# A perceiver kernel on one Trainium2 core: the scores for the block maxima taken in three split passes

## The chip, the cores and the metric

One core of a Trainium2 chip (trn2). The metric is the device time of one execution in microseconds (us), the median of three runs. About 1% (some 14 us) is what a measurement of this kernel tells from no change.

## The reference

The program is two transformer layers over 128 query tokens (`x`, 128 x 512) and a context of 12544 tokens (`ctx`, 12544 x 512). The part that matters here is the cross attention of the second layer, 16 heads of width 32, all 12544 context tokens as keys:

```python
q = _qdq(x) @ _qdq(wq).T + bq
kv = cond @ wkv.T + bkv            # cond is ctx, 12544 x 512
k, v = jnp.split(kv, 2, axis=-1)
attn = softmax(einsum('bnhd,bmhd->bhnm', q, k) / sqrt(32), axis=-1)
o = einsum('bhnm,bmhd->bnhd', attn, v)
out = _qdq(o) @ _qdq(wp).T + bp
```

The softmax over 12544 keys is done in two rounds: the first finds the maximum score of each query and head, the second computes the scores again, takes the exponentials against that maximum and sums the values.

## The kernel before, in words

The five engines run streams of their own and meet at counting semaphores. Everything before the cross attention (first-layer attention, a state space part, a ternary feed-forward) and after it (a causal attention, a mixture of experts) is not touched by the change. In the stages before, TensorE also projects the values of the first 13 blocks ("fill", lines 555 to 575) whenever it would wait.

**Keys and blocks.** The 12544 keys are cut into 25 blocks: 24 of 512 and a last one of 256. A block is handled in quanta. A key quantum `("k", g)` makes the keys of four heads (128 rows, 512 columns); there are four for each block. A value quantum `("v", g)` makes 128 values and exists only from block 13 on, since the earlier ones are done ahead. So blocks 1 to 12 have the quanta k k k k, blocks 13 to 23 have k v k v k v k v, and block 24 has k v k v k k with 256 columns in the key quanta.

**TensorE** (lines 815 to 910). `project_keys` (825) runs 12 matmuls of 128 x 128 by 512 columns in fp32r: the context and the weights are both split into an upper and a lower part, and upper x upper, lower weight x upper, upper x lower are summed in one PSUM bank (4 to 7 in turn). `scores(b, g)` (L843 to L847) multiplies the queries of four heads with the keys of the block: four matmuls, one for each head, each on 32 of the array's rows (row tile j) and into its own bank (0 to 3), in plain f32. In the profile each of the 400 f32 matmuls of L846 stands as two, so x800. The order is written out by hand: after key quantum (b, g) come the scores of the block before, (b-1, g), then the value quantum if there is one:

```python
for what, g in quanta(b):
    quantum(b, what, g)
    if what == "k":
        scores(b - 1, g)
```

The scores wait until VectorE has taken the maximum of the scores before them (`max_done`), since banks 0 to 3 are all in use. The turned scores of the second round (L857 to L863) start with four fp32r matmuls on 32-row tiles (L857) and go on with 16 f32 matmuls (L862, two instructions each); the weighing of the values is L874.

**ScalarE** copies each projected quantum out of PSUM: keys with the bias added (L1225, into `k_new`), values at L1061. Once in a block, after its second quantum, it writes the upper part of the next block of context (`ctx_high`, L1215, 2048 columns). Strict order.

**GpSimd** writes the lower part of that context block by a subtraction with both inputs in SBUF (L516); the next block's projection waits for it (`ctx_split`).

**VectorE** in this stage only takes the maximum over 512 keys of four heads from PSUM (L1610), 100 times. After the last one it forms the negated maxima (L1612 to L1621), and in the second round adds the weights up (L1628).

**SyncE** (SP) issues all transfers on one queue: context blocks in, keys and values out to HBM (L367, L371), and for the second round back in (`fetch`, L381 and L386). `fetch(0)` and `fetch(1)` are issued when q4 and the last context split are done; behind them in the same stream come the weights of the next layer (in_qa, in_kva, in_qbn, in_qbp, 7.5 MB) and then `fetch(2)`, which waits until the fourth group of turned scores is done (`st_done`).

**Memory.** All of it lies in one SBUF tensor at hand-given offsets. The blocks read back for the second round go to 8192 and 10240 (keys) and 12288 and 14336 (values), its weights to 16384 and 18432.

Of the kernel before, what the change touches and what calls it, by code (L numbers as in the profile page):

```python
# [21 lines left out]
ALU = mybir.AluOpType  # L22
ACT = mybir.ActivationFunctionType
F32 = mybir.dt.float32
# [7 lines left out]
P = 128  # L32
# [15 lines left out]
KB = 512  # L48
BLOCKS = (LK + KB - 1) // KB
# [3 lines left out]
KEYS = [min(KB, LK - b * KB) for b in range(BLOCKS)]  # L53
# [15 lines left out]
L1X_W = dict(raw_k=35584, wq=42752, wp=44800, rows=46848, raw=(10240, 12288))  # L69
L1X_T = dict(wqT=8192, k=(0, 2048), v=(4096, 6144), kb=(8192, 10240), vb=(12288, 14336), p=(16384, 18432),  # L70
             oT=22528, sum=20480, qT=23808, mx=23040)
L1X_R = dict(kh=25344, kl=27392, vh=38528, vl=40576, ch=(29440, 31488), cl=(33536, 35584), mrow=24320, ones=24832,
             mh=24960)
FILL = dict(raw_v=40576, raw=(42624, 43136, 43648), h=(44160, 44672, 45184), l=(45696, 46208, 46720),
# [58 lines left out]
def build(nc, A, out):  # L133
    with ExitStack() as st:
# [3 lines left out]
        def sem(name):  # L138
            return st.enter_context(nc.semaphore(name))
# [5 lines left out]
        def half_tensor(name, off, *shape):  # L145
            return nc.alloc_sbuf_tensor_at(name, [P, *shape], F32R, offset=base + 4 * off)

        r = L1X_R
# [5 lines left out]
        ctx_l = [half_tensor("ctx_l_a", r["cl"][0], 4, KC, P), half_tensor("ctx_l_b", r["cl"][1], 4, KC, P)]  # L154
        fill_h = [half_tensor(f"fill_h_{k}", o, KC, P) for k, o in enumerate(FILL["h"])]
        fill_l = [half_tensor(f"fill_l_{k}", o, KC, P) for k, o in enumerate(FILL["l"])]
        neg_max_rows = half_tensor("neg_max_rows", r["mrow"], 512)
        ones_r = half_tensor("ones_r", r["ones"], P)
        neg_max_h = half_tensor("neg_max_h", r["mh"], H)
# [13 lines left out]
        pk = st.enter_context(nc.psum_tensor("pk", [P, 8, 512], F32))  # L173
# [25 lines left out]
        k_new = [R(o, 4, KB) for o in L1X_T["k"]]  # L199
# [5 lines left out]
        qT = R(L1X_T["qT"], 4, P)  # L205
# [5 lines left out]
        dve_s = Steps(sem("dve_steps"), DVE_STEPS)  # L211
# [25 lines left out]
        proj_copied = sem("keys_values_copied")  # L237
        k_spilled = [sem("keys_spilled_even"), sem("keys_spilled_odd")]
        v_spilled = [sem("values_spilled_even"), sem("values_spilled_odd")]
        s_done = sem("scores_done")  # L240
        max_done = sem("block_max_done")
        k_back = [sem("keys_loaded_even"), sem("keys_loaded_odd")]
        v_back = [sem("values_loaded_even"), sem("values_loaded_odd")]
# [26 lines left out]
        def copied_after(b, what, g):  # L270
            return first_q[b] + quanta(b).index((what, g)) + 1
# [23 lines left out]
        def _(sp):  # L295
# [77 lines left out]
            def fetch(b):  # L373
                n, nt = KEYS[b], TILES[b]
                if b < 2:
                    sp.wait_ge(*dve_s["q4"])
                    sp.wait_ge(ctx_split, BLOCKS)
                else:
                    sp.wait_ge(st_done, first_t[b - 1])
                sp.wait_ge(k_spilled[b % 2], 16 * (b // 2 + 1))  # L380
                sp.dma_start(k_old[b % 2][:, :, 0:n], k_spill[b, :, :, 0:n]).then_inc(k_back[b % 2], 16)  # L381
                if b >= 2:
                    sp.wait_ge(pv_done, first_t[b - 1])
                if b >= FILLED_BLOCKS:
                    sp.wait_ge(v_spilled[b % 2], 16 * values_spilled_by(b))
                sp.dma_start(v_old[b % 2][:, 0:nt, :], v_spill[b, :, 0:nt, :]).then_inc(v_back[b % 2], 16)  # L386
# [16 lines left out]
            for b in range(2, BLOCKS):  # L403
# [7 lines left out]
                if b in (7, 9, 11, 13):  # L411
# [5 lines left out]
                    o = 2048 * ((b - 7) // 2)  # L417
# [106 lines left out]
        def _(pe):  # L524
            mm = nc.tensor.matmul
# [58 lines left out]
            for h in range(2):  # L584
                for c in range(KC):
                    m = mm(pk[0:96, 1, h * P:(h + 1) * P], wdq[:, c, h * 96:(h + 1) * 96], xT[:, c, :],
                           start=(c == 0), stop=(c == KC - 1))
# [4 lines left out]
            for h in range(H):  # L592
                for c in range(2):
                    m = mm(bank4(2, h), wuq[:, c, h * P:(h + 1) * P], qc[:, c, :], start=(c == 0), stop=(c == 1))
# [3 lines left out]
            for h in range(H):  # L598
                b = (6 + h // 4) % 8
                for c in range(2):  # L600
                    m = mm(pk[:, b, (h % 4) * P:(h % 4 + 1) * P], wqr[:, c, h * P:(h + 1) * P], qc[:, c, :],
                           start=(c == 0), stop=(c == 1))
# [5 lines left out]
            for h in range(H):  # L608
                m = mm(bank4(2, h), wuk[:, h, :], qn[:, h, :], start=True, stop=True)
            m.then_inc(*pe_s.done("q_abs0"))  # L610

            g = R(t["g"], WIN, D)
            pe.wait_ge(gathered, 16 * WIN)
            pe.wait_ge(*dve_s["qr0"])
            for j in range(WIN):
# [6 lines left out]
                for c in range(KC):  # L622
                    m = turn(pk[:, (6 + j) % 8, c * P:(c + 1) * P], g[:, j, c * P:(c + 1) * P])
# [6 lines left out]
            for j in range(3):  # L630
                for c in range(KC):
                    m = mm(pk[:, j, 0:384], wkvc[:, c, :], gT[:, 3 * j:3 * j + 3, c, :],
                           start=(c == 0), stop=(c == KC - 1))
# [5 lines left out]
            for j in range(WIN):  # L639
                m = mm(pk[:, 3 + j // 3, (j % 3) * P:(j % 3 + 1) * P], kcT[:, j, :], R(w["kr"], P), start=True, stop=True)  # L640
# [4 lines left out]
            for j in range(WIN):  # L645
                m = turn(pk[:, j // 3, (j % 3) * P:(j % 3 + 1) * P], kr[:, j, :])
            m.then_inc(*pe_s.done("krT"))
            for b in range(NB):
                m = turn(bank4(3, b, rows=WK), R(t["kcb"], NB, WK)[:, b, :])
# [6 lines left out]
            for b in range(NB):  # L656
                o = pk[:, b // 4, (b % 4) * WK:(b % 4 + 1) * WK]
                mm(o, qa[:, b, :], kcT[:, :, b * TB:(b + 1) * TB], start=True, stop=False)
                m = mm(o, qr[:, b, :], krT[:, :, b * TB:(b + 1) * TB], start=False, stop=True)
# [4 lines left out]
            for b in range(NB):  # L664
                m = turn(bank4(0, b, rows=WK), pr[:, b, :])
# [6 lines left out]
            for b in range(NB):  # L672
                if b == 12:
                    pe.wait_ge(fill_copied, 7)
                m = mm(bank4(4, b), kb[:, b, :], pT[:, b, :], start=True, stop=True)
# [5 lines left out]
            for h in range(H):  # L681
                m = mm(bank4(0, h), wuv[:, h, :], ocT[:, h, :], start=True, stop=True)
# [29 lines left out]
            for h in range(8):  # L712
                r = 64 * (h % 2)
                m = mm(pk[:, h % 2, (h // 2) * P:(h // 2 + 1) * P], qk[r:r + 64, h // 2, :],
                       qk[r:r + 64, 4 + h // 2, :], start=True, stop=True)
# [4 lines left out]
            for h in range(8):  # L720
                m = turn(bank4(0, h), pr[:, h, :])
# [5 lines left out]
            for h in range(8):  # L727
                r = 64 * (h % 2)
                m = mm(pk[r:r + 64, 2, (h // 2) * P:(h // 2 + 1) * P], v[:, h * 64:(h + 1) * 64],
                       pT[:, (h % 2) * 4 + h // 2, :], start=True, stop=True)  # L730
# [22 lines left out]
            for c in range(DC):  # L753
                m = mm(pk[:, 4, 0:P], xp[:, c, 0:P], uc[:, c, :], start=(c == 0), stop=(c == DC - 1))
            m.then_inc(*pe_s.done("dt2"))
            for c in range(DC):
                m = mm(pk[0:32, 5, 0:P], xp[:, c, P:160], uc[:, c, :], start=(c == 0), stop=(c == DC - 1))
# [7 lines left out]
            for s in range(NS):  # L765
                m = mm(bank4(0, s), ident[0:32, s:s + 1].broadcast_to([32, P]), bcT, start=True, stop=True)
# [3 lines left out]
            for s in range(NS):  # L770
                m = mm(bank4(4, s), ident[0:32, NS + s:NS + s + 1].broadcast_to([32, P]), bcT, start=True, stop=True)
# [4 lines left out]
            for c in range(DC):  # L776
# [4 lines left out]
                for s in range(NS):  # L781
                    m = mm(pk[:, c // 4, (c % 4) * P:(c % 4 + 1) * P], ident, hc[:, s, :],  # L782
                           start=(s == 0), stop=(s == NS - 1))
# [23 lines left out]
            for c in range(KC):  # L807
                for m_ in range(KC):
                    m = turn(pk[:, c, m_ * P:(m_ + 1) * P], wq[:, m_, c * P:(c + 1) * P])
            m.then_inc(*pe_s.done("wqT4"))  # L810
            pe.wait_ge(*dve_s["x3"])
            for c in range(KC):
                for m_ in range(KC):
                    m = turn(pk[:, 4 + c, m_ * P:(m_ + 1) * P], wp[:, m_, c * P:(c + 1) * P])
# [23 lines left out]

            def scores(b, g):
                n = KEYS[b]  # L840
                pe.wait_ge(proj_copied, copied_after(b, "k", g))
                if 4 * b + g:
                    pe.wait_ge(max_done, 4 * b + g)  # L843
                for j in range(4):
                    r = slice(32 * j, 32 * j + 32)
                    m = mm(pk[:, j, 0:n], qT[r, g, :], k_new[b % 2][r, g, 0:n], start=True, stop=True)  # L846
                m.then_inc(s_done, 1)  # L847

            def turned_scores(T):
# [54 lines left out]
            for g in range(4):  # L904
                m = turn(pk[:, 4, g * P:(g + 1) * P], xn[:, g * P:(g + 1) * P])
# [153 lines left out]
        def _(act):  # L1059
# [157 lines left out]
            def take(b, what, g):  # L1217
                i = copied_after(b, what, g) - 1
                act.wait_ge(proj_done, i + 1)
                if what == "k":  # L1220
                    if b >= 2 and g == 0:
                        act.wait_ge(k_spilled[b % 2], 16 * (b // 2))
                        act.wait_ge(s_done, 4 * (b - 1))
                    n = KEYS[b]
                    m = nc.scalar.activation(k_new[b % 2][:, g, 0:n], pk[:, 4 + i % 4, 0:n], ACT.Identity,  # L1225
                                             bias=cols[:, 72 + g:73 + g])
                else:
                    if b >= FILLED_BLOCKS + 2 and g == 0:
                        act.wait_ge(v_spilled[b % 2], 16 * values_spilled_by(b - 2))
                    m = copy(v_new[b % 2][:, g, :], pk[:, 4 + i % 4, :])  # L1230
                m.then_inc(proj_copied, 1)

            def weights(T):
                act.wait_ge(st_done, T + 1)
# [66 lines left out]
        def _(dve):  # L1301
# [3 lines left out]
            def link(ins):  # L1305

                n_chain[0] += 1
                ins.then_inc(dve_chain, 1)
                dve.wait_ge(dve_chain, n_chain[0])
# [294 lines left out]
                                 bc(cols[:, 68:72].unsqueeze(2), P, 4, P), ALU.add), "q4")  # L1604
            link(V.memset(xn[:, :], 0.0))
            link(V.memset(ones_r[:, :].bitcast(F32), 1.0))
            for b in range(BLOCKS):
                for g in range(4):
                    dve.wait_ge(s_done, 4 * b + g + 1)
                    V.tensor_reduce(peak[:, b, 4 * g:4 * g + 4], pk[:, 0:4, 0:KEYS[b]], AX, ALU.max).then_inc(max_done, 1)  # L1610
            dve.wait_ge(max_done, 4 * BLOCKS)
# [280 lines left out]
```

## Time and profile before

| what | value |
|---|---|
| time, median of 3 runs | 1444.69 us (1442.62 to 1454.98) |
| the profiled execution, its own time | 1441.48 us |
| its span in the profile | 1439.6 us |
| TensorE, VectorE, ScalarE, GpSimd busy | 1282.5, 761.6, 505.4, 246.2 us |
| mean granted TensorE clock | 0.953 of full speed |
| moved by DMA | 252.88 MB |

The span is the profiled part of one execution; 1.9 us of the execution's own time lie outside it. PE is the matmul stream of TensorE, PEld its weight loads, DVE is VectorE, ACT ScalarE, POOL GpSimd, SP SyncE. "L846" is line 846 of the kernel. `x12` is a count. A row of the timeline has its start, its duration, the engine and line, what is written and read, and in brackets how long the engine had been idle and who released it.

### The profile page before, as it was taken

How to read it: one execution, taken by the hardware profiler on the slowest of the kernel's cores; microseconds unless marked ns; L12 is line 12 of the kernel's file. 1: busy time of each engine (PE TensorE's matmuls, PEld its weight loads, DVE VectorE, ACT ScalarE, POOL GpSimd, SP SyncE). 2: the span in 40 equal slices, each digit the busy share in tenths (PEclk: the TensorE clock that was granted, in tenths of full speed). 3: DMA queues.
4: the chain of work that ended last, by engine and by line, in shares of the span. 5: the costliest groups of instructions: out<-in, count | busy, mean ns of one | idle time of the engine just before them, and what ended most of it. 6: DMA issues, size and time to landing. Idle time of an engine off the chain costs nothing.

```text
span 1439.6 us, 26941 instructions
## 1 busy us (share of the span) xinstructions
PE 1282.5 (89%) x12218; PEld 942.7 (65%) x12218; DVE 761.6 (53%) x566; ACT 505.4 (35%) x700; POOL 246.2 (17%) x109
## 2 busy tenths in 40 slices
PE   4999989998879999999999999878999996868765
PEld 4876777786756666667677677566878775755211
DVE  1634758994645555533333333467989986253101
ACT  0220455772112223222222222156777773012000
POOL 5320215761033222312112111000000000000000
PEclk9999989999989999999999999979999998878988
DMA  9677434343223343332242241396766650552796
GB/s 252 230 306 304 161 110 146 110 132 133 80 88 117 140 153 117 118 144 90 95 168 89 99 150 59 142 367 253 281 237 224 220 188 28 213 222 88 304 418 248
DMA packets 50642, 252.88 MB, mean 176 GB/s; under 512 B 6096, under 2 KB 7632, under 8 KB 27936
## 3 DMA queue, kind: packets, MB, share of 16 engines
q1 hardware_dynamic: 43760, 237.72, 44.4%
q10 hardware_dynamic: 5760, 10.49, 2.1%
q0 software_dynamic: 1008, 2.95, 0.6%
q8 instruction: 96, 1.57, 0.4%
q14 instruction: 18, 0.15, 0.0%
HBM read 199.49 MB, written 51.64 MB: 174 GB/s over the span
## 4 chain that ended last, share of the span: by engine, by line
PE 72%; DVE 9%; issue 8%; DMA 4%; SPq 3%; ACT 1%; POOL 1%; DVEq 0%; POOLq 0%; ACTq 0%
PE pk L825 19%; PE pk L835 9%; PE pk L572 8%; PE pk L846 7%; PE pk L874 5%; PE pk L862 5%; DVE big L1628 5%; PE pk L541 4%; PE pk L549 3%; PE pk L857 2%; PE pk L782 2%; DMA big<-in_uk 2%; SPq L422 2%; DMA big<-in_moe 1%; SPq L425 1%
## 5 line engine op out<-in xcount | busy, mean ns | idle before, releaser
L1610 DVE TENSOR_REDUCE big<-pk 128x4 f32<-128x2048 f32 (+1 forms) x100 | 224.9, 2249 | 293.0 <-PE pk L846 293.0
L1061 ACT ACTIVATE big<-pk 128x512 f32<-128x512 f32 (+4 forms) x134 | 79.0, 602 | 462.4 <-PE pk L835 153.5
L1628 DVE TENSOR_TENSOR big<-big 128x2048 f32<-128x2048 f32 x97 | 222.3, 2292 | 32.3 <-ACT big L1241 20.0
L1225 ACT ACTIVATE big<-pk,cols 128x512 f32<-128x512 f32 (+1 forms) x100 | 67.9, 679 | 240.1 <-PE pk L825 240.1
L492 POOL TENSOR_TENSOR fill_l<-big,fill_h 128x512 fp32r<-128x512 f32 x52 | 107.5, 2077 | 145.0 <-ACT fill_h L1061 145.0
L1241 ACT ACTIVATE big<-pk 128x1536 f32<-128x1536 f32 (+2 forms) x98 | 123.8, 1263 | 0.0
L846 PE MATMUL pk<-big 32*128 32x512 f32 (+1 forms) x800 | 113.9, 639 | 7.7 <-DVE big L1610 7.7
L862 PE MATMUL pk<-big 32*128 32x128 f32 x3136 | 109.9, 274 | 8.4 <-issue 8.4
L862 PEld LDWEIGHTS pk<-big 32*128 32x128 f32 x3136 | 108.4, 190 | 12.8 <-issue 9.0
L874 PE MATMUL pk<-big 128*32 128x128 f32 x3136 | 109.1, 279 | 5.9 <-issue 4.6
L874 PEld LDWEIGHTS pk<-big 128*32 128x32 f32 x3136 | 80.9, 111 | 21.2 <-issue 8.3
L475 POOL TENSOR_TENSOR rstd<-var,mhalf 128x1 f32<-128x1 f32 (+1 forms) x8 | 4.6, 571 | 517.6 <-DVE var L1646 328.9
L516 POOL TENSOR_TENSOR ctx_l_a<-big,ctx_h_a 128x2048 fp32r<-128x2048 f32 (+1 forms) x13 | 57.2, 4397 | 203.7 <-ACT ctx_h_a L1215 203.7
L825 PE MATMUL pk<-ctx_h_a,wk_h 128*128 128x512 f32 (+1 forms) x208 | 83.0, 399 | 8.8 <-POOL ctx_l_a L516 8.8
L572 PE MATMUL pk<-wv_h,fill_h 128*128 128x512 f32 x208 | 85.5, 411 | 4.6 <-POOL fill_l L492 4.6
L1239 ACT ACTIVATE big<-pk 128x512 f32<-128x512 f32 x98 | 58.7, 599 | 82.7 <-PE pk L862 74.8
L516 POOL TENSOR_TENSOR ctx_l_b<-big,ctx_h_b 128x2048 fp32r<-128x2048 f32 x12 | 55.1, 4588 | 180.7 <-ACT ctx_h_b L1215 180.7
L572 PE MATMUL pk<-wv_h,fill_l 128*128 128x512 f32 x208 | 83.9, 403 | 0.0
L572 PE MATMUL pk<-wv_l,fill_h 128*128 128x512 f32 x208 | 83.4, 401 | 0.0
L825 PE MATMUL pk<-ctx_h_a,wk_l 128*128 128x512 f32 (+1 forms) x208 | 80.2, 386 | 0.0
L825 PE MATMUL pk<-ctx_l_a,wk_h 128*128 128x512 f32 (+1 forms) x208 | 79.7, 383 | 0.0
L825 PE MATMUL pk<-ctx_h_b,wk_h 128*128 128x512 f32 x192 | 77.6, 404 | 0.9 <-DVE big L1603 0.9
(310 smaller groups left out, 2124.8 us busy)
## 6 DMA issues: line engine op xcount, KB each, us to landing
big<-in_moe SPq DMA_DIRECT2D x32, 1024.0 KB, 15.9
big<-in_ctxT SPq DMA_DIRECT2D x24, 1024.0 KB, 6.9
k_spill<-big SPq DMA_DIRECT2D x24, 1024.0 KB, 4.6
big<-k_spill SPq DMA_DIRECT2D x24, 1024.0 KB, 4.9
big<-v_spill SPq DMA_DIRECT2D x24, 1024.0 KB, 5.3
big<-in_moe SPq DMA_DIRECT2D x32, 512.0 KB, 17.8
v_spill<-big SPq DMA_DIRECT2D x11, 1024.0 KB, 4.8
v_spill<-big SPq DMA_DIRECT2D x33, 256.0 KB, 3.3
```

What stands on the lines that cost most here:

```text
L492: nc.gpsimd.tensor_tensor(fill_l[i % 3][:, :, :], fill_raw[i % 3], fill_h[i % 3][:, :, :].bitcast(F32), ALU.subtract).then_inc(fill_split, 1)
L516: nc.gpsimd.tensor_tensor(ctx_l[b % 2][:, 0:nt], ctx_raw[b % 2][:, 0:nt], ctx_h[b % 2][:, 0:nt].bitcast(F32), ALU.subtract).then_inc(ctx_s ...
L572: m = mm(pk[:, fill_bank(i), :], x[i % 3][:, k // 3, :], a[:, k // 3, :], start=(k == 0), stop=(k == 3 * KC - 1), skip_group_check=True)
L825: m = mm(pk[:, 4 + i % 4, 0:n], a[:, c, gs], x[b % 2][:, 0:nt, c, :], start=(c == 0 and j == 0), stop=(c == KC - 1 and j == 2))
L835: m = mm(pk[:, 4 + i % 4, :], x[b % 2][:, kt, c, :], a[:, c, :], start=(c == 0 and j == 0), stop=(c == KC - 1 and j == 2))
L846: m = mm(pk[:, j, 0:n], qT[r, g, :], k_new[b % 2][r, g, 0:n], start=True, stop=True)
L862: m = mm(pk[:, (4 * T + j) % 7, g * P:(g + 1) * P], k_old[b % 2][r, g, kt * P:(kt + 1) * P], qT[r, g, :], start=False, stop=(g == 3), skip ...
L874: m = mm(pk[32 * j:32 * j + 32, 7, g * P:(g + 1) * P], v_old[b % 2][:, kt, 32 * h:32 * h + 32], p_T[T % 2][:, j, g * P:(g + 1) * P], start ...
L1061: return nc.scalar.activation(dst, src, ACT.Copy)
L1241: m = nc.scalar.activation(p_T[T % 2][:, 1:1 + n, :], pk[:, b1:b1 + n, :], ACT.Exp, scale=scale)
L1610: V.tensor_reduce(peak[:, b, 4 * g:4 * g + 4], pk[:, 0:4, 0:KEYS[b]], AX, ALU.max).then_inc(max_done, 1)
L1628: V.tensor_tensor(p_sum, p_sum, p_T[T % 2], ALU.add).then_inc(added, 1)
```

## The change

The scores of the first round are taken from split operands in fp32r, in three passes. ScalarE writes the upper part of each key quantum (`key_h`) right after it has copied it out of PSUM, and waits for its own copy first. VectorE writes the lower part (`key_low`, a subtraction with both inputs in SBUF, 128 x 512), for block b+1 ahead of each maximum of block b, and waits for ScalarE's part. The queries are split once, after q4. `scores` waits for `key_split` in place of `proj_copied` and issues 12 matmuls in place of 4: for each of (upper q, upper k), (lower q, upper k), (upper q, lower k) four of them, one on each row tile. The new tensors lie where the second round puts its keys, values and weights, so `fetch(0)` and `fetch(1)` now wait until all 100 scores are done.

```diff
--- before.py
+++ after.py
@@ -69,6 +69,7 @@
 L1X_W = dict(raw_k=35584, wq=42752, wp=44800, rows=46848, raw=(10240, 12288))
 L1X_T = dict(wqT=8192, k=(0, 2048), v=(4096, 6144), kb=(8192, 10240), vb=(12288, 14336), p=(16384, 18432),
              oT=22528, sum=20480, qT=23808, mx=23040)
+L1X_K = dict(h=(14336, 16384), l=(18432, 20480), qh=8192, ql=8704)
 L1X_R = dict(kh=25344, kl=27392, vh=38528, vl=40576, ch=(29440, 31488), cl=(33536, 35584), mrow=24320, ones=24832,
              mh=24960)
 FILL = dict(raw_v=40576, raw=(42624, 43136, 43648), h=(44160, 44672, 45184), l=(45696, 46208, 46720),
@@ -154,6 +155,10 @@
         ctx_l = [half_tensor("ctx_l_a", r["cl"][0], 4, KC, P), half_tensor("ctx_l_b", r["cl"][1], 4, KC, P)]
         fill_h = [half_tensor(f"fill_h_{k}", o, KC, P) for k, o in enumerate(FILL["h"])]
         fill_l = [half_tensor(f"fill_l_{k}", o, KC, P) for k, o in enumerate(FILL["l"])]
+        key_h = [half_tensor(f"key_h_{k}", o, 4, KB) for k, o in enumerate(L1X_K["h"])]
+        key_l = [half_tensor(f"key_l_{k}", o, 4, KB) for k, o in enumerate(L1X_K["l"])]
+        q_h = half_tensor("q_h", L1X_K["qh"], 4, P)
+        q_l = half_tensor("q_l", L1X_K["ql"], 4, P)
         neg_max_rows = half_tensor("neg_max_rows", r["mrow"], 512)
         ones_r = half_tensor("ones_r", r["ones"], P)
         neg_max_h = half_tensor("neg_max_h", r["mh"], H)
@@ -238,6 +243,8 @@
         k_spilled = [sem("keys_spilled_even"), sem("keys_spilled_odd")]
         v_spilled = [sem("values_spilled_even"), sem("values_spilled_odd")]
         s_done = sem("scores_done")
+        key_upper = sem("key_upper_written")
+        key_split = sem("key_split")
         max_done = sem("block_max_done")
         k_back = [sem("keys_loaded_even"), sem("keys_loaded_odd")]
         v_back = [sem("values_loaded_even"), sem("values_loaded_odd")]
@@ -373,7 +380,7 @@
             def fetch(b):
                 n, nt = KEYS[b], TILES[b]
                 if b < 2:
-                    sp.wait_ge(*dve_s["q4"])
+                    sp.wait_ge(s_done, 4 * BLOCKS)
                     sp.wait_ge(ctx_split, BLOCKS)
                 else:
                     sp.wait_ge(st_done, first_t[b - 1])
@@ -838,12 +845,14 @@
 
             def scores(b, g):
                 n = KEYS[b]
-                pe.wait_ge(proj_copied, copied_after(b, "k", g))
+                pe.wait_ge(key_split, 4 * b + g + 1)
                 if 4 * b + g:
                     pe.wait_ge(max_done, 4 * b + g)
-                for j in range(4):
-                    r = slice(32 * j, 32 * j + 32)
-                    m = mm(pk[:, j, 0:n], qT[r, g, :], k_new[b % 2][r, g, 0:n], start=True, stop=True)
+                for k, (q, x) in enumerate(((q_h, key_h), (q_l, key_h), (q_h, key_l))):
+                    for j in range(4):
+                        r = slice(32 * j, 32 * j + 32)
+                        m = mm(pk[:, j, 0:n], q[r, g, :], x[b % 2][r, g, 0:n], start=(k == 0), stop=(k == 2),
+                               skip_group_check=True)
                 m.then_inc(s_done, 1)
 
             def turned_scores(T):
@@ -1229,6 +1238,9 @@
                         act.wait_ge(v_spilled[b % 2], 16 * values_spilled_by(b - 2))
                     m = copy(v_new[b % 2][:, g, :], pk[:, 4 + i % 4, :])
                 m.then_inc(proj_copied, 1)
+                if what == "k":
+                    act.wait_ge(proj_copied, i + 1)
+                    copy(key_h[b % 2][:, g, 0:n], k_new[b % 2][:, g, 0:n]).then_inc(key_upper, 1)
 
             def weights(T):
                 act.wait_ge(st_done, T + 1)
@@ -1604,8 +1616,21 @@
                                  bc(cols[:, 68:72].unsqueeze(2), P, 4, P), ALU.add), "q4")
             link(V.memset(xn[:, :], 0.0))
             link(V.memset(ones_r[:, :].bitcast(F32), 1.0))
+            link(V.tensor_copy(q_h[:, :, :], qT))
+            link(V.tensor_tensor(q_l[:, :, :], qT, q_h[:, :, :].bitcast(F32), ALU.subtract))
+
+            def key_low(b, g):
+                n = KEYS[b]
+                dve.wait_ge(key_upper, 4 * b + g + 1)
+                V.tensor_tensor(key_l[b % 2][:, g, 0:n], k_new[b % 2][:, g, 0:n], key_h[b % 2][:, g, 0:n].bitcast(F32),
+                                ALU.subtract).then_inc(key_split, 1)
+
+            for g in range(4):
+                key_low(0, g)
             for b in range(BLOCKS):
                 for g in range(4):
+                    if b + 1 < BLOCKS:
+                        key_low(b + 1, g)
                     dve.wait_ge(s_done, 4 * b + g + 1)
                     V.tensor_reduce(peak[:, b, 4 * g:4 * g + 4], pk[:, 0:4, 0:KEYS[b]], AX, ALU.max).then_inc(max_done, 1)
             dve.wait_ge(max_done, 4 * BLOCKS)
```

## Rows read from the trace of the kernel before

**Rows 1.** The chain that ended last, in order of time: start us, us, what.

```profile
549.46 2.94 PE pk L825 x12
552.41 1.07 PE pk L846 x8
...
678.29 2.94 PE pk L835 x12
681.23 2.72 PE pk L825 x12
```

**Rows 2.** The timeline of a key quantum before block 13 (some rows).

```profile
504.18 1.14 PE L846 MATMUL pk<-big 32*128 32x512 f32 x8
...
508.30 0.69 ACT L1225 ACTIVATE big<-pk,cols 128x512 f32<-128x512 f32 x1 [3.33 <-PE pk L825]
508.88 1.90 ACT L1215 ACTIVATE ctx_h_b<-big 128x2048 fp32r<-128x2048 f32 x1
...
510.86 4.58 POOL L516 TENSOR_TENSOR ctx_l_b<-big,ctx_h_b 128x2048 fp32r<-128x2048 f32 x1 [11.48 <-ACT ctx_h_b L1215]
```

**Rows 3.** The timeline of TensorE at a turned score of the second round.

```profile
1004.84 0.51 PE L857 MATMUL pk<-neg_max_rows,ones_r 32*128 32x512 f32 x4
1004.95 1.10 PEld L862 LDWEIGHTS pk<-big 32*128 32x128 f32 x32
1005.18 1.06 PE L862 MATMUL pk<-big 32*128 32x128 f32 x32
```

**Rows 4.** Groups by line and shape: busy us, mean ns of one, idle before.

```profile
L1061 ACT ACTIVATE fill_h<-big 128x512 fp32r<-128x512 f32 x52 | 32.3, 627 | 2.9 <-DMA big<-in_ctxT 2.9
...
L1474 DVE TENSOR_TENSOR xn<-xn,big 128x512 f32<-128x512 f32 x1 | 0.7, 692 | 0.0
...
L1610 DVE TENSOR_REDUCE big<-pk 128x4 f32<-128x2048 f32 x96 | 220.0, 2292 | 287.8 <-PE pk L846 287.8
```

**Rows 5.** The timeline of VectorE and GpSimd, two places in earlier stages.

```profile
221.88 2.20 DVE L1515 TENSOR_TENSOR big<-big 128x1024 f32<-128x1024 f32 x1
...
220.76 2.23 POOL L492 TENSOR_TENSOR fill_l<-big,fill_h 128x512 fp32r<-128x512 f32 x1 [14.05 <-ACT fill_h L1061]
...
397.52 4.71 DVE L1327 TENSOR_SCALAR xn<-xres,sc,rstd 128x512 f32<-128x512 f32 x1 [0.67 <-POOL rstd L475]
...
397.45 4.50 POOL L516 TENSOR_TENSOR ctx_l_a<-big,ctx_h_a 128x2048 fp32r<-128x2048 f32 x1
```

**Rows 6.** The timeline of GpSimd in a block with value quanta.

```profile
703.95 4.57 POOL L516 TENSOR_TENSOR ctx_l_b<-big,ctx_h_b 128x2048 fp32r<-128x2048 f32 x1 [22.36 <-ACT ctx_h_b L1215]
```

**Rows 7.** The end of the first round: chain, SyncE, DMA issues (KB each, us to landing).

```profile
935.88 1.24 DVE big L1610
...
937.25 1.27 PE pk L846 x8
...
967.46 0.43 PE pk L857 x3
...
927.21 0.87 SPq L381 DMA_DIRECT2D big<-k_spill  x1
...
955.49 0.33 SPq L381 DMA_DIRECT2D big<-k_spill  x1
...
big<-k_spill SPq DMA_DIRECT2D x1, 1024.0 KB, 7.7
...
big<-k_spill SPq DMA_DIRECT2D x1, 1024.0 KB, 8.5
...
big<-k_spill SPq DMA_DIRECT2D x24, 1024.0 KB, 4.9
```

**Rows 8.** TensorE by stretches of time: us, busy (x), PEclk, DMA share, GB/s.

```profile
976.00:979.40 3.40, 1.75 (x60) 1.00 1.00 405
...
1156.80:1160.20 3.40, 1.49 (x40) 1.00 0.83 284
1160.20:1163.60 3.40, 3.40 (x60) 0.50 0.21 84
```

## The prediction

> **What bounds the kernel now.** I read the busy times first (the table above), then the chain in time, then the timelines of its pieces. TensorE is busy for 1282.5 of 1439.6 us, and from 424 to 923 us the chain holds nothing but TensorE. A key quantum before block 13 costs 2.94 us of projection and 1.07 us of scores, 4.01 us together; from block 13 on a value quantum comes in between, 2.94 + 2.72 + 1.07 = 6.73 us [rows 1]. VectorE's maximum, 2.29 us [rows 4], fits under both; ScalarE and GpSimd wait. So a microsecond off the scores is a microsecond off the time only while VectorE's work for one quantum stays shorter than TensorE's. The change takes something off TensorE and puts a chain ScalarE to VectorE in front of each maximum. I ask what that chain costs, and what else VectorE meets in it.
>
> **TensorE's own part.** Removed: 1.07 us of f32 scores for a quantum. Added: twelve fp32r matmuls on 32-row tiles. The trace shows four of just this kind and size [rows 3]: they start at 1004.84 and what follows starts at 1005.18, so the four run beside each other and a first pass with its weight load costs 0.34 us. A further pass costs what an fp32r matmul of 512 columns costs in a row of them, 2.72 / 12 = 0.23 us [rows 1]. On leaving the 32-row tiles the next projection pays some 0.11 us (half of 2.94 - 2.72). Three passes: 0.34 + 2 x 0.23 + 0.11 = 0.91 us; I take 0.90, a gain of 0.17 us a quantum. Bounds: 0.80 if the entry is hidden too, 1.13 if every pass pays the 0.34. Twelve one after the other (2.7 us) are excluded by rows 3. Natural intervals become 3.84 and 6.56 us.
> The Trainium skill has a rule that speaks against the 0.23: in "TensorE: Matmul & The Clock Gate", section "The mechanism", a weight load overlaps running matmuls only if its row group is another one, and here passes 2 and 3 load the rows that pass 1 is using. The row disagrees: L862's loads begin 0.11 us after L857's matmuls, on the same rows, and its matmuls 0.34 us after them [rows 3]. By the rule the sum is that of rival two.
>
> **The new chain ahead of a maximum.** I count from P, where ScalarE begins to copy the key quantum; the scores of the block before start at P - 0.11 (508.19 against 508.30, one period of 4.01 us after the first row of rows 2). The copy takes 0.69 us [rows 2]. ScalarE then waits for itself (0.03, as one dependent step after another) and writes the upper part, 0.63 us [L1061 in rows 4]; handing over 0.04. At P + 1.39 VectorE may subtract: 0.69 us for two SBUF inputs of 128 x 512 [L1474 in rows 4]. Only then, in order behind it, comes the maximum of the scores that ended long before: 0.03 + 2.29, so P + 4.40, and 0.13 us later TensorE may start the next scores (937.12 to 937.25 [rows 7]): P + 4.53. Its natural start is P - 0.11 + 3.84 = P + 3.73. So a score waits 0.80 us. The next one does not, since TensorE comes late by itself: every second score waits, 0.40 us on average before block 13. With value quanta the natural start is P + 6.45 and nothing waits. Queued behind the waiting score on TensorE is all the rest: the next projection, then ScalarE's copy of it.
>
> **What VectorE meets: GpSimd.** The trace shows two collisions [rows 5]. L1515 (two SBUF inputs) was due at 221.88 while GpSimd's subtraction ran until 222.99; it ended at 224.08, 1.09 us later, about what its 1024 columns need (0.69 us for 512 [rows 4]). L1327 was due at 397.52, GpSimd ran until 401.95, and it ended at 402.23. Both stood still until GpSimd's instruction was over. The maximum reads PSUM and ran beside L516 (4.57 us) unharmed: its mean is 2.29 us over 96 [rows 4]; the new subtraction has two SBUF inputs and won't.
> Before block 13: ctx_high comes after quantum 1 and now behind the upper part, so at P1 + 1.38; 1.90 us of it, 0.08, then GpSimd from P1 + 3.36 to P1 + 7.94 [rows 2]. P2 is P1 + 3.84 + 0.80 = P1 + 4.64; the subtraction due at P1 + 6.03 ends some 0.55 us after GpSimd, at P1 + 8.49 (half of L1515's 1.09 for half its columns; at most the whole 0.69). Maximum and signal: P1 + 10.94 = P2 + 6.30. The next scores' natural start is P2 + 3.73: a wait of 2.57 us. The scores after that wait for nothing (3.45 us from start of the scores to the signal is under 3.84). A block costs 4 x 3.84 + 0.80 + 2.57 = 18.73 us against 16.05: 2.68 x 12 blocks = +32.2 us.
> From block 13: the scores of quantum 1 stand at 683.95 + 3 x 6.73 = 704.14 [rows 1], so P1 = 704.25, and GpSimd runs from 703.95 to 708.52 [rows 6], P1 + 4.27. Subtraction, maximum and signal end at P1 + 4.27 + 0.55 + 0.03 + 2.29 + 0.13 = P1 + 7.27; natural P1 + 6.45; wait 0.82. A block: 26.92 - 4 x 0.17 + 0.82 = 27.06, +0.14 x 11 = +1.5 us.
> The next block's projection waits for GpSimd (P1 + 7.94) only from P1 + 11 on: covered. Splitting the queries and block 0's keys is 5 subtractions and a copy, under 4.2 us on VectorE, beside a projection of 2.94 us; the first scores need only two of them. I cost it at nothing.
>
> **The clock.** A wait of 2.57 us leaves TensorE idle. After 1.91 us idle near 1158 (1.49 us busy in 3.4 [rows 8]) the granted clock was 0.50, 1.2 GHz, for the next 3.4 us with TensorE busy throughout; with 1.75 us busy in 3.4, round a wait of 2.74 us at 977.75, it stayed at 1.00. The low stretch costs half of 3.4, 1.7 us, and nothing covers it, as TensorE is the late one after the long wait. Bounds: no block, +0; all 12, +20.4. The new waits lie near both rows, but come whole after a busy stretch, like the first; I take 9 of 12: +15.3 us.
>
> **The end.** Block 24 has short quanta: 8 scores at 0.17 less, one maximum 0.2 later: -1 us. The fetches move: fetch(0) was issued at 927.21 and now waits for the last scores, 938.52 by the old times [rows 7], 11.4 us later. Behind it on SyncE's queue are fetch(1), four weight loads and fetch(2). The keys of block 0 land after some 4.9 us at best 3.5, at 943.5, where the turned scores began at 943.9: covered. Block 2's keys landed at 955.49 + 8.5 = 964.0, straight behind the weights; they come 11.4 later, less the 2.8 us by which an empty queue beats the first fetch's 7.7 (4.9 is the median [rows 7]): 972.6, and the turned scores of tile 8 want them at 967.46. +5.1 us, bounds 0 (another stall of that stretch is swallowed) and 8.
>
> **The sum.** 32.2 + 1.5 + 15.3 - 1 + 5.1 = +53.1 us on the execution's 1441.5: 1494.6. The median of the runs is 3.2 us above this execution; I don't add it. Forecast 1495 us.
>
> **Rivals.** One, GpSimd doesn't hold VectorE up (not slower). Then the chain costs 0.80 twice a block: 16.96 against 16.05, +10.9 us; the value blocks gain 0.17 x 44 = 7.5; with -1 and +5.1 it is 1449 us, within 1%. For it: every collision in rows 5 is with other instructions. Against: L516 itself is one of them, and L1515 has the operand form of the new subtraction. It would decide if the subtraction ran beside L516 in 0.69 us. Two, each pass pays its weight load (scores 1.11 us): waits shrink to 0.59 and 2.36, a block 19.15, +37.2; value blocks 27.7, +8.6; end +5; clock 15.3: 1508 us. Against: rows 3. Three, as forecast but the clock holds: 1479 us. For it: the row at 976. Four, faster: VectorE's chain is hidden too, 100 x 0.17 = 17 us: 1424 us, if the fetches are covered as well. The chain has no such slack. That the scores aren't cheaper at all is within two.
>
> **Chances.** Forecast 0.45, clock holds 0.27, rule on weight loads 0.08, something slower still 0.06: 0.86 slower by over 1%. GpSimd harmless 0.10: within 1%. Faster 0.04. Without rival one and four and the dearest few per cent the time lies between 1463 (clock holds, block 2's keys in time, GpSimd's hold partly missed) and 1522 (the rule's passes and a clock drop in each block).
>
> **What would show it.** The timeline of a block before 13: the subtraction of the third quantum lasts some 2.5 us where its brothers take 0.69, and ends 0.55 us after L516; TensorE waits 2.6 us for L1610 before the fourth scores and 0.8 before the second. Interval of scores' starts free of waits: 3.84. The waits list gives TensorE on L1610 some 40 us before block 13 and 9 after. Granted clock 0.50 stretches between 420 and 660. The first use of block 2's keys 5 us late. Wrong if the subtractions beside L516 take 0.7 us, or if the scores take over 1 us.

## The result and the profile after

The changed kernel takes 1494.8 us, median of four runs (1491.6 to 1498.05), beside 1443.9 us before: a ratio of 1.0335, 95% interval 1.0291 to 1.038. It is slower, by 50.9 us; 1495 us was forecast. The profiled execution took 1498.05 us, its span is 1496.2 us.

The page's part 1 and two of its groups, to be held against the table of before and against [rows 4]:

```profile
PE 1290.7 (86%) x12618; PEld 979.5 (65%) x12618; DVE 871.9 (58%) x668; ACT 567.6 (38%) x800; POOL 243.0 (16%) x109
...
L1625 DVE TENSOR_TENSOR key_l<-big,key_h 128x512 fp32r<-128x512 f32 (+1 forms) x100 | 117.2, 1176 | 215.9 <-ACT key_h L1070 215.8
L1635 DVE TENSOR_REDUCE big<-pk 128x4 f32<-128x2048 f32 (+1 forms) x100 | 224.1, 2241 | 12.9 <-PE pk L854 12.9
```

No engine has become full. But the new subtraction's mean is 1.18 us where its form takes 0.69, and the maximum (L1610 before, L1635 now) waits for TensorE for 12.9 us in all in place of 293.0: in VectorE's order it now stands behind the subtraction, and is mostly late by that. The chain in time shows what, in one block before 13:

```profile
481.44 0.70 ACT big L1234
482.13 0.02 issue
482.16 0.64 ACT key_h L1070
482.80 0.02 issue
482.82 0.69 DVE key_l L1625
483.51 2.21 DVE big L1635
485.72 0.14 issue
485.86 0.97 PE pk L854 x11
486.83 2.96 PE pk L832 x12
489.79 0.02 issue
489.81 0.70 ACT big L1234
490.51 0.02 issue
490.54 0.64 ACT key_h L1070
491.18 0.02 issue
491.20 2.48 DVE key_l L1625
493.69 2.21 DVE big L1635
495.90 0.14 issue
496.03 1.21 PE pk L854 x12
497.25 4.28 PE pk L832 x12
```

Read it as a relay: ScalarE's copy, the upper part, VectorE's subtraction, the maximum, and only then TensorE's scores, where [rows 1] had TensorE alone. The subtraction takes 0.69 us at 482.82 and 2.48 at 491.20. GpSimd's timeline has the reason:

```profile
488.53 4.60 POOL L523 TENSOR_TENSOR ctx_l_b<-big,ctx_h_b 128x2048 fp32r<-128x2048 f32 x1 [13.96 <-ACT ctx_h_b L1224]
```

It ends at 493.13, the subtraction at 493.68, 0.55 us later. TensorE's timeline gives the three passes of one score and the projection that follows; its row after the long wait has that wait in brackets:

```profile
481.33 0.51 PE L854 MATMUL pk<-key_h,q_h 32*128 32x512 f32 x4
481.66 0.41 PE L854 MATMUL pk<-key_h,q_l 32*128 32x512 f32 x4
481.90 0.41 PE L854 MATMUL pk<-key_l,q_h 32*128 32x512 f32 x4
482.24 0.50 PE L832 MATMUL pk<-ctx_h_a,wk_h 128*128 128x512 f32 x1
...
496.03 0.51 PE L854 MATMUL pk<-key_h,q_h 32*128 32x512 f32 x4 [2.39 <-DVE big L1635]
```

And by stretches of time (columns as in [rows 8]), around that wait:

```profile
493.00:496.40 3.40, 1.01 (x11) 1.00 0.37 154
496.70:500.10 3.40, 3.40 (x15) 0.51 1.00 325
```

The projection behind the wait took 4.28 us instead of 2.96 [chain above]; ten stretches of 3.4 us at 1.2 GHz lie between 438 and 661 us. The stages, from the starts of the scores, the end of the last maximum and the starts of the turned scores in the two traces, in us:

| stretch | before | after | after - before |
|---|---|---|---|
| start to the first scores | 423.9 | 422.5 | -1.4 |
| the 48 key quanta of blocks 1 to 12 | 192.6 | 238.3 | +45.7 |
| the 44 pairs of quanta of blocks 13 to 23 | 295.0 | 295.7 | +0.7 |
| block 24, to the end of the last maximum | 28.2 | 27.4 | -0.8 |
| to the turned scores of tile 8 | 27.6 | 32.7 | +5.1 |
| to those of the last tile | 230.7 | 231.7 | +1.0 |
| to the end | 241.6 | 247.8 | +6.2 |

The last line is not the change's: nothing differs there, and in the eight profiled executions of this study that stretch took from 241.6 to 247.9 us in no order of the kernels. The first line isn't either (421.9 to 428.8 us in the eight). The spans differ by 56.6 us, without the last line by 50.4; the medians differ by 50.9.

### The profile page after: what moved, and what is told of

Its sections match the earlier page's. It is cut to its first block, busy times and chain, and to the rows that moved or that the text cites. A ratio compares the mean times of both kernels' runs of the same rounds, so it can differ in the third digit from the quotient of the medians.

```text
span 1496.2 us, 27943 instructions
## 1 busy us (share of the span) xinstructions
PE 1290.7 (86%) x12618; PEld 979.5 (65%) x12618; DVE 871.9 (58%) x668; ACT 567.6 (38%) x800; POOL 243.0 (16%) x109
## 4 chain that ended last, share of the span: by engine, by line
PE 59%; DVE 17%; issue 8%; DMA 6%; ACT 5%; SPq 3%; POOL 1%; DVEq 0%; POOLq 0%; ACTq 0%
PE pk L832 13%; PE pk L579 8%; PE pk L842 7%; DVE big L1635 6%; PE pk L883 5%; DVE key_l L1625 5%; PE pk L871 5%; PE pk L854 4%; PE pk L548 3%; PE pk L556 3%; DVE big L1653 3%; PE pk L866 2%; DMA big<-in_wv 2%; PE pk L789 2%; ACT big L1234 2%
## 5 line engine op out<-in xcount | busy, mean ns | idle before, releaser
L1625 DVE TENSOR_TENSOR key_l<-big,key_h 128x512 fp32r<-128x512 f32 (+1 forms) x100 | 117.2, 1176 | 215.9 <-ACT key_h L1070 215.8
L1635 DVE TENSOR_REDUCE big<-pk 128x4 f32<-128x2048 f32 (+1 forms) x100 | 224.1, 2241 | 12.9 <-PE pk L854 12.9
L499 POOL TENSOR_TENSOR fill_l<-big,fill_h 128x512 fp32r<-128x512 f32 x52 | 103.7, 2003 | 147.9 <-ACT fill_h L1070 147.9
L854 PE MATMUL pk<-key_h,q_h 32*128 32x512 f32 (+1 forms) x400 | 50.9, 494 | 51.2 <-DVE big L1635 51.2
L523 POOL TENSOR_TENSOR ctx_l_a<-big,ctx_h_a 128x2048 fp32r<-128x2048 f32 (+1 forms) x13 | 57.5, 4423 | 226.8 <-ACT ctx_h_a L1224 226.8
L832 PE MATMUL pk<-ctx_h_a,wk_h 128*128 128x512 f32 (+1 forms) x208 | 86.2, 414 | 8.8 <-POOL ctx_l_a L523 8.8
L523 POOL TENSOR_TENSOR ctx_l_b<-big,ctx_h_b 128x2048 fp32r<-128x2048 f32 x12 | 55.4, 4615 | 203.9 <-ACT ctx_h_b L1224 203.9
L832 PE MATMUL pk<-ctx_h_a,wk_l 128*128 128x512 f32 (+1 forms) x208 | 83.2, 400 | 0.0
L832 PE MATMUL pk<-ctx_l_a,wk_h 128*128 128x512 f32 (+1 forms) x208 | 82.9, 398 | 0.0
```

The lines of the kernel that those rows point to most:

```text
L499: nc.gpsimd.tensor_tensor(fill_l[i % 3][:, :, :], fill_raw[i % 3], fill_h[i % 3][:, :, :].bitcast(F32), ALU.subtract).then_inc(fill_split, 1)
L523: nc.gpsimd.tensor_tensor(ctx_l[b % 2][:, 0:nt], ctx_raw[b % 2][:, 0:nt], ctx_h[b % 2][:, 0:nt].bitcast(F32), ALU.subtract).then_inc(ctx_s ...
L832: m = mm(pk[:, 4 + i % 4, 0:n], a[:, c, gs], x[b % 2][:, 0:nt, c, :], start=(c == 0 and j == 0), stop=(c == KC - 1 and j == 2))
L854: m = mm(pk[:, j, 0:n], q[r, g, :], x[b % 2][r, g, 0:n], start=(k == 0), stop=(k == 2), skip_group_check=True)
L1625: V.tensor_tensor(key_l[b % 2][:, g, 0:n], k_new[b % 2][:, g, 0:n], key_h[b % 2][:, g, 0:n].bitcast(F32), ALU.subtract).then_inc(key_split, 1)
```

## The experiments

Six kernels, each the changed one with one or two edits, compared with the kernel before on the same chip (1445.65 us in the first four, 1443.63 in the last two).

**e1_psum: the subtraction with one SBUF input.** Same engine, same place.

```diff
-                V.tensor_tensor(key_l[b % 2][:, g, 0:n], k_new[b % 2][:, g, 0:n], key_h[b % 2][:, g, 0:n].bitcast(F32),
-                                ALU.subtract).then_inc(key_split, 1)
+                    V.scalar_tensor_tensor(out=key_l[b % 2][:, g, 0:n], in0=pk[:, 4 + i % 4, 0:n],
+                                           scalar=cols[:, 72 + g:73 + g], in1=key_h[b % 2][:, g, 0:n].bitcast(F32),
+                                           op0=ALU.add, op1=ALU.subtract).then_inc(key_split, 1)
```

(from block 1 on; block 0 keeps the old form.)

> The lower key part is written by the same engine at the same place, but reads the projection from PSUM (add the bias, subtract the upper part), so that it has one SBUF input in place of two. Theory (the subtraction stands still while GpSimd's L516 runs, and the wait that this makes drops the clock): both go, every second score still waits 0.8 us, a block before 13 takes 16.96 us in place of 20.15, a block after it 26.3 in place of 27.07: 1451 us, with no subtraction over 0.8 us and no stretch at clock 0.50 between 430 and 640. Rival (the long wait is the length of the chain ScalarE, VectorE, maximum, or VectorE's own work): the chain is as long as before, about 1490 us.

Measured: 1452.72 us, ratio 1.0049 (1.0029 to 1.007). The third subtraction of a block on VectorE's timeline, beside GpSimd's:

```profile
483.10 0.75 DVE L1630 SCALAR_TENSOR_TENSOR key_l<-pk,cols,key_h 128x512 fp32r<-128x512 f32 x1 [1.68 <-ACT key_h L1070]
...
480.33 4.61 POOL L523 TENSOR_TENSOR ctx_l_b<-big,ctx_h_b 128x2048 fp32r<-128x2048 f32 x1 [12.27 <-ACT ctx_h_b L1224]
```

It lies wholly inside GpSimd's 4.61 us and takes its own 0.75. The scores of a block start 4.56, 3.88, 4.56, 3.88 us apart, 16.9 us a block; no 0.50 stretch is left between 430 and 930 us. That is rival one's world, made by hand. The long wait is not the chain's length: the chain is even 0.06 us longer. The edit changes two things at once, the source of one input and the kind of instruction. The kernel before has the same kind with both inputs in SBUF, once free and once while GpSimd ran from 236.37 for 2.28 us:

```profile
230.57 1.23 DVE L1518 SCALAR_TENSOR_TENSOR big<-big 128x1024 f32<-128x1024 f32 x1
...
237.53 2.20 DVE L1519 SCALAR_TENSOR_TENSOR big<-big 128x1024 f32<-128x1024 f32 x1
```

The second takes 0.97 us longer, so this kind is held too, and what frees it in e1_psum is the second SBUF input that it no longer has. That isn't the only form that is held: L1327 in [rows 5] has one large SBUF input and stood still as well.

**e2_order: the maximum first.**

```diff
-                    if b + 1 < BLOCKS:
-                        key_low(b + 1, g)
                     dve.wait_ge(s_done, 4 * b + g + 1)
                     V.tensor_reduce(peak[:, b, 4 * g:4 * g + 4], pk[:, 0:4, 0:KEYS[b]], AX, ALU.max).then_inc(max_done, 1)
+                    if b + 1 < BLOCKS:
+                        key_low(b + 1, g)
```

> VectorE takes the maximum first and writes the lower key part behind it; nothing else differs. Theory (the cost is that the maximum stands behind the subtraction, not the work itself): the subtraction beside GpSimd still takes up to 2.5 us, but TensorE never waits for the maximum; a block before 13 takes 15.4 us, after it 26.3, no clock drops there: 1432 us, below the kernel before. Rival (VectorE has too much to do, 2.29 + 0.69 us for a quantum and the hold): waits stay, 1465 us or more.

Measured: 1435.38 us, ratio 0.993 (0.9905 to 0.9956). TensorE's scores no longer wait for the maximum at all, and start 3.85 us apart; blocks 1 to 12 take 185.0 us, 13 to 23 take 287.8. The hold is still there, on both sides of it:

```profile
490.80 5.04 POOL L523 TENSOR_TENSOR ctx_l_a<-big,ctx_h_a 128x2048 fp32r<-128x2048 f32 x1 [10.37 <-ACT ctx_h_a L1224]
...
494.55 1.85 DVE L1625 TENSOR_TENSOR key_l<-big,key_h 128x512 fp32r<-128x512 f32 x1
496.32 2.28 DVE L1633 TENSOR_REDUCE big<-pk 128x4 f32<-128x2048 f32 x1
```

The subtraction stands for 1.2 us behind GpSimd, and the maximum that follows it is late, but TensorE isn't. So VectorE's amount of work was never the cost.

**e3_fetch: the first fetches at their old time.** The split tensors go where nothing is fetched.

```diff
-L1X_K = dict(h=(14336, 16384), l=(18432, 20480), qh=8192, ql=8704)
+L1X_K = dict(h=(44800, 16384), l=(18432, 20480), qh=22528, ql=47872)
...
-                    sp.wait_ge(s_done, 4 * BLOCKS)
+                    sp.wait_ge(*dve_s["q4"])
```

> The changed kernel with the split keys and queries at other places of SBUF, so that the first two fetches are issued at their old time. Theory: 5 us less than the changed kernel, 1490 us, the turned scores of tile 8 no longer wait for block 2's keys; the first round stays as it is. Rival (another stall of that stretch takes its place): no difference, 1495 us.

Measured: 1491.2 us, ratio 1.033 (1.0304 to 1.0356): by the time alone it is no different from the changed kernel. The traces tell the two apart. In the changed kernel's list of waits between 984 and 1020 us stands

```profile
PE pk L866 <- DMA big<-k_spill: 4.1, 1, 4.1
```

and in e3_fetch's there is no such line; from the end of the last maximum to the turned scores of tile 8 it takes 28.1 us, where the changed kernel takes 32.7 and the one before 27.6. The keys of block 2, issued at 999.15 us, landed after 17.5 us in the changed kernel, and after 8.6 in e3_fetch (8.5 before). The first round stays at 238.3 us.

**e4_order_fetch: both edits.**

> Both: maximum first, and fetches at their old time. Theory: the gains add up, 1427 us, 17 us under the kernel before (100 scores at 0.17 us less). Rival (the gain on TensorE is lost to something in the second round): 1435 us or more.

Measured: 1430.51 us, ratio 0.9903 (0.9881 to 0.9924). The fastest of all, 15 us under the kernel before that was measured beside it, and 3.5 us above what was expected. Tile 8 comes 29.7 us after the last maximum, 3.1 earlier than in e2_order; the intervals of the two ratios overlap, so the fetch's part is again seen in the trace and not proven by the time.

**e5_busy: work for TensorE in the long wait.** Its results are overwritten by the next projection.

```diff
+                if g == 3 and b < 12:
+                    i = copied_after(b + 1, "k", 3)
+                    pe.wait_ge(proj_copied, i - 3)
+                    for _ in range(9):
+                        mm(pk[:, 4 + i % 4, :], wk_h[:, 0, 0:P], wk_h[:, 0, :], start=True, stop=True)
```

> The changed kernel, and before the fourth scores of each block up to 12 nine more fp32r matmuls of 512 columns (2.1 us) into the PSUM bank that the next projection overwrites anyway, where TensorE waits some 2.4 us for the maximum. Theory (the wait costs its own length and then, by the clock that falls to 1.2 GHz behind it, 1.6 us more in ten of twelve blocks): the clock stays at 1.00 there, a block takes 18.6 us in place of 20.15, 1478 us. Rival (the low clock is hidden, or has another cause): still 0.50 stretches or blocks of 20 us, 1495 us or more.

Measured: 1476.57 us, ratio 1.0231 (1.0194 to 1.0268, the changed kernel's is 1.0291 to 1.038): 108 useless matmuls make the kernel some 18 us faster. Blocks 1 to 12 take 221.5 us in place of 238.3, 16.9 of the 18. The chain of waits is the same to 0.1 us, the projection behind the long wait is not:

```profile
489.28 2.44 DVE key_l L1630
491.72 2.21 DVE big L1640
493.93 0.04 issue
493.97 0.96 PE pk L859 x8
494.94 2.96 PE pk L832 x12
```

2.96 us against 4.28. By stretches, 430 to 650 us is at full clock, with all engines' columns (PE, PEld, DVE, ACT, POOL, PEclk):

```profile
430.00:650.00 220.00, 210.34 (x1252) 149.33 (x1251) 159.52 (x96) 83.66 (x108) 55.27 (x12) 1.00 0.32 115
```

**e6_pieces: GpSimd's subtraction in four.**

```diff
-                nc.gpsimd.tensor_tensor(ctx_l[b % 2][:, 0:nt], ctx_raw[b % 2][:, 0:nt],
-                                        ctx_h[b % 2][:, 0:nt].bitcast(F32), ALU.subtract).then_inc(ctx_split, 1)
+                for c in range(nt):
+                    m = nc.gpsimd.tensor_tensor(ctx_l[b % 2][:, c], ctx_raw[b % 2][:, c],
+                                                ctx_h[b % 2][:, c].bitcast(F32), ALU.subtract)
+                m.then_inc(ctx_split, 1)
```

> The changed kernel with GpSimd's subtraction of a context block (L523, 4.6 us) cut into four of 512 columns each. Theory (VectorE stands still until the running instruction of GpSimd ends, and gets in then): the third subtraction of a block takes at most 1.9 us in place of 2.5, the wait of the fourth scores falls from 2.4 to under 1.6 us, the clock mostly stays, a block takes 17 to 18.3 us: 1455 to 1470 us. Rival (VectorE waits until GpSimd has no more work, or both share a bandwidth): the third subtraction as long as before, 1490 us or more.

Measured: 1463.18 us, ratio 1.0126 (1.009 to 1.0162).

```profile
491.81 1.62 DVE L1627 TENSOR_TENSOR key_l<-big,key_h 128x512 fp32r<-128x512 f32 x1 [1.67 <-ACT key_h L1072]
...
489.10 5.47 POOL L524 TENSOR_TENSOR ctx_l_b<-big,ctx_h_b 128x512 fp32r<-128x512 f32 x4 [12.25 <-ACT ctx_h_b L1226]
```

VectorE gets in at the end of a piece, and GpSimd's last piece waits in turn: it takes 1.73 us where the others take 1.29, and the four 5.47. A block takes 17.7 us, and from block 13 on the wait is gone (6.57 us apart throughout). VectorE is held by the running instruction, not by GpSimd's backlog: the subtraction ends 0.55 us after the third piece (493.43 and 492.88). The profiled execution reached the first scores only at 428.75 us, 6.3 later than the changed kernel's, most of it in the first stages, where nothing differs; whether the other runs did so is not known, so what the edit is worth is known only to a few microseconds.

## Why the prediction was right, and which of its terms were off

**TensorE's part.** 0.90 us a score; the passes start at 481.33, 481.66, 481.90 and the projection at 482.24: 0.91 us. Intervals free of waits are 3.86 and 6.57 us (3.84 and 6.56 were worked out). Rival two's rule on weight loads (the Trainium skill, "TensorE: Matmul & The Clock Gate", "The mechanism": loads overlap running matmuls only in another row group) would want 0.34 us for each later pass; the trace disagrees here too, with 0.24 us from the second pass to the third, on the same rows.

**The chain ahead of a maximum.** Every second score waits, as said, but 0.67 us and not 0.80 (4.53 against 3.86). The term mis-sized is the hand-over within VectorE: the maximum starts 0.61 us after the subtraction (482.82 and 483.43 in VectorE's timeline) and not 0.72, since the one starts before the other ends.

**GpSimd.** The third subtraction took 2.48 us (some 2.5 forecast) and ended 0.55 us after L523 (0.55). The wait was 2.45 us (6.31 against 3.86; 2.57 forecast, the same 0.1 is missing). From block 13 on, 0.79 us (0.82), though VectorE is held longer there than before:

```profile
695.97 3.52 DVE L1625 TENSOR_TENSOR key_l<-big,key_h 128x512 fp32r<-128x512 f32 x1 [3.68 <-ACT key_h L1070]
```

The 6.57 us between scores cover most of it. This wait comes ten times and not eleven: the context of block 24 is half as large, GpSimd's instruction takes 2.39 us and is over in time. TensorE's waits for the maximum add up to 35.9 and 7.2 us in the profile (40 and 9 forecast). e1_psum and e6_pieces show that it is this hold and what releases it; e2_order shows that it costs only because the maximum stands behind it. The Trainium skill has a rule for such a pair ("SBUF — State Buffer", "Who interferes with whom": a VectorE instruction with two SBUF inputs contends with a GpSimd one that reads SBUF, for an exclusive lock, and one with at most one SBUF input doesn't, outside the modes that use both of VectorE's port pairs); the traces agree, with 2.48 against 0.75 us.

**The clock.** Forecast: 9 of 12 blocks at 1.7 us, 15.3. Measured: 10 stretches; the interval behind the long wait was 5.45 us in place of 3.86, so 1.6 us each, 15.7 in all. e5_busy returned 18 us (1494.8 to 1476.57), 16.9 of them here. The number of blocks was a choice between two rows that disagreed [rows 8], and came out one short; that nine times 1.7 and ten times 1.57 lie so near each other is luck.

**The sum.** Blocks 1 to 12 were 32.2 + 15.3 = 47.5 us, measured 45.7: the waits were forecast 2.2 us too dear and the clock 0.4 too cheap. For 13 to 23 it was +1.5, measured +0.7, mostly for the eleventh wait; block 24 -1, measured -0.8; the late fetch +5.1, measured +5.1 (the first fetch moves by 11.3 us in rows 7 and not 11.4). Not foreseen were -1.4 ahead of the first scores and +1.0 in the second round. The forecast of 1495 stood on the profiled execution's 1441.5 us, 2.4 below the median before, and its +53.1 is 2.2 above the 50.9 measured: the two errors cancel. That the total agrees with the median to 0.2 us is luck; the mechanism is right, and the steps to about 2 us.

**Rivals.** One (1449 us) was wrong for this kernel and right for e1_psum, 1452.7. Three (1479, the clock holds) is e5_busy's 1476.6. Four (the chain hidden, 1424) comes near with e4_order_fetch, 1430.5.

## What to carry to other kernels

Work moved to an engine with half its time free is not free: ask what stands behind it in that engine's order, and put what another engine waits for ahead of it. Here two swapped lines turn 51 us lost into about 10 won. Before two engines that read the same memory are given work side by side, look in the trace for an instruction of theirs that lasted longer than its form, and at what was running when it ended. And price a wait of TensorE with the slow clock behind it: here, in ten blocks of twelve, 2.4 us of waiting cost 4.0.

## What was not expected of the hardware

Being held is mutual and depends on who comes first: in e2_order a subtraction of VectorE starts 0.11 us ahead of GpSimd's at 490.80, and L523 takes 5.04 us in place of 4.60 (5.03 to 5.16 in each of the first twelve blocks). VectorE's row there:

```profile
490.69 0.68 DVE L1625 TENSOR_TENSOR key_l<-big,key_h 128x512 fp32r<-128x512 f32 x1
```

And a wait of 2.4 us before block 13 dropped the clock ten times in twelve, while the waits of some 0.6 us there and of 0.73 from block 13 on (idle time in TensorE's rows) never did.
